# Two attention blocks on eight cores: ScalarE sums the third output block, and the results leave in another order

### Which function is being tuned?

```python
out = jnp.einsum('bchw,oc->bohw', out, w_out) + b_out[None, :, None, None]
return x + group_norm(out, gn2_w, gn2_b)      # 8 groups of 32 channels, eps 1e-5
```

### What does the change do?

ScalarE makes the channel sums of block (1,0) with two passes that accumulate along the row (the value, and its square), scaled, with the bias inside. VectorE runs `bn_stats` on the three other blocks. The group matmul of half 1 becomes four matmuls into one PSUM tile: bias columns with epsilon, the statistics of block (1,1) at half weight, ScalarE's sums, and the cross terms of mean and bias. GpSimd prepares the bias columns and the half-weight matrix early. In the final part, chunk 0 of each half is scaled and summed by VectorE and offset by ScalarE; chunk 1 is scaled by ScalarE and summed by GpSimd (half 0) or VectorE (half 1). ScalarE stores block (1,0) itself; SyncE stores (0,0), (0,1) and (1,1).

```diff
@@ sync
-            for h in range(CH):
-                for j in range(NJ):
-
-                    sp.wait_ge(result_ready[h][j], 1)
-                    sp.dma_start(out[h, :, chunk(j)], result[:, h, chunk(j)]).then_inc(stored, 16)
+            for h, j in ((0, 0), (0, 1), (1, 1)):
+
+                sp.wait_ge(result_ready[h][j], 1)
+                sp.dma_start(out[h, :, chunk(j)], result[:, h, chunk(j)]).then_inc(stored, 16)
@@ tensor
-            for h in range(CH):
-                average_eps(O, h)
-            for h in range(CH):
-                group_average(O, h)
+            average_eps(O, 0)
+            pe.wait_ge(o_bias_ready, 6)
+            pe.wait_ge(avg_half_ready, 1)
+            pe.matmul(gn_ps[O, 1], lhsT=avg_half[:, :], rhs=bias_cols[:, :], start=True, stop=False)
+            group_average(O, 0)
+            pe.wait_ge(gn_stats[O][1], 2)
+            pe.matmul(gn_ps[O, 1][:, MEAN:SQUARE + 1], lhsT=avg_half[:, :], rhs=gn_chan[:, O, 1, 0:2], start=False, stop=False)
+
+            pe.wait_ge(o_sums_ready, 3)
+            pe.matmul(gn_ps[O, 1], lhsT=avg[GROUP_YO][:, :], rhs=o_sums[:, :], start=False, stop=False)
+            pe.wait_ge(o_cross_ready, 2)
+            pe.matmul(gn_ps[O, 1][:, SQUARE:NEG_MEAN + 1], lhsT=avg_half[:, :], rhs=o_cross[:, :],
+                      start=False, stop=True).then_inc(gn_grouped[O][1], 1)
@@ vector
-            def first_half_sum(j):
-                dve.wait_ge(o_scaled, j + 1)
-                dve.tensor_tensor(result[:, 0, chunk(j)], result[:, 0, chunk(j)], ys[:, 0, chunk(j)], ALU.add).then_inc(result_ready[0][j], 1)
+            def last_cross():
+
+                mean = gn_chan[:, O, 1, 0:1]
+                dve.wait_ge(gn_stats[O][1], 2)
+                dve.wait_ge(o_bias_ready, 6)
+                dve.scalar_tensor_tensor(o_cross[:, 0:1], mean, two_bias[:, :], mean, ALU.add, ALU.mult).then_inc(o_cross_ready, 1)
+                dve.tensor_scalar(o_cross[:, 1:2], mean, -1.0, None, ALU.mult).then_inc(o_cross_ready, 1)
+
+            def scaled_sum(h):
+                dve.wait_ge(gn_ready[O][h], 2)
+                dve.scalar_tensor_tensor(result[:, h, chunk(0)], o_bank(h, 0), gn_scale[:, O, h:h + 1], ys[:, h, chunk(0)],
+                                         ALU.mult, ALU.add).then_inc(o_summed, 1)
 
             for j in range(NJ):
                 o_statistics(0, j)
             aggregate(O, 0)
-            o_statistics(1, 0)
             moments(O, 0)
             o_statistics(1, 1)
             group_variance(O, 0)
-            aggregate(O, 1)
-            moments(O, 1)
+            dve.wait_ge(gn_stats[O][1], 1)
+            dve.bn_aggr(gn_chan[:, O, 1, 0:2], gn_raw[:, O, 1, 1:2, :]).then_inc(gn_stats[O][1], 1)
+            last_cross()
             dve.wait_ge(out_base_ready, 1)
             affine(O, 0)
             group_variance(O, 1)
-            first_half_sum(0)
+            scaled_sum(0)
             affine(O, 1)
-
-            dve.wait_ge(gn_ready[O][1], 2)
-            dve.scalar_tensor_tensor(result[:, 1, chunk(0)], o_bank(1, 0), gn_scale[:, O, 1:2], ys[:, 1, chunk(0)], ALU.mult, ALU.add).then_inc(o_summed, 1)
-            dve.wait_ge(o_scaled, NJ + 1)
+            scaled_sum(1)
+            dve.wait_ge(o_scaled, 2)
             dve.tensor_tensor(result[:, 1, chunk(1)], result[:, 1, chunk(1)], ys[:, 1, chunk(1)], ALU.add).then_inc(result_ready[1][1], 1)
@@ scalar
-            act.wait_ge(gn_ready[O][0], 2)
-            for j in range(NJ):
-                act.activation(result[:, 0, chunk(j)], o_bank(0, j), ACT.Identity, scale=gn_scale[:, O, 0:1], bias=gn_off[:, O, 0:1]).then_inc(o_scaled, 1)
-            act.wait_ge(gn_ready[O][1], 2)
-            act.activation(result[:, 1, chunk(1)], o_bank(1, 1), ACT.Identity, scale=gn_scale[:, O, 1:2], bias=gn_off[:, O, 1:2]).then_inc(o_scaled, 1)
-            act.wait_ge(o_summed, 1)
-            act.activation(result[:, 1, chunk(0)], result[:, 1, chunk(0)], ACT.Identity, bias=gn_off[:, O, 1:2]).then_inc(result_ready[1][0], 1)
+            def o_sum(column, func, scale):
+
+                act.activation(sum_scratch[:, column, :], o_bank(1, 0), func, scale=scale, bias=sum_bias[:, column:column + 1],
+                               accum_out=o_sums[:, column:column + 1]).then_inc(o_sums_ready, 1)
+
+            def o_scale(h):
+                act.wait_ge(gn_ready[O][h], 2)
+                act.activation(result[:, h, chunk(1)], o_bank(h, 1), ACT.Identity, scale=gn_scale[:, O, h:h + 1],
+                               bias=gn_off[:, O, h:h + 1]).then_inc(o_scaled, 1)
+
+            def o_offset(h):
+                act.wait_ge(o_summed, h + 1)
+                act.activation(result[:, h, chunk(0)], result[:, h, chunk(0)], ACT.Identity, bias=gn_off[:, O, h:h + 1]).then_inc(result_ready[h][0], 1)
+
+            act.wait_ge(o_bias_ready, 6)
+            act.wait_ge(o_mm, 3)
+            o_sum(MEAN, ACT.Identity, 1.0 / N)
+            o_sum(SQUARE, ACT.Square, 1.0 / 32)
+            act.wait_ge(o_sums_ready, 1)
+            act.activation(o_sums[:, NEG_MEAN:NEG_MEAN + 1], o_sums[:, MEAN:MEAN + 1], ACT.Copy, scale=-1.0).then_inc(o_sums_ready, 1)
+            o_scale(0)
+            o_offset(0)
+            o_scale(1)
+            o_offset(1)
+            act.wait_ge(result_ready[1][0], 1)
+            act.dma_start(out[1, :, chunk(0)], result[:, 1, chunk(0)]).then_inc(stored, 16)
@@ gpsimd
+            pool.wait_ge(avg_yo_ready, 1)
+            pool.tensor_scalar(avg_half[:, :], avg[GROUP_YO][:, :], 0.5, None, ALU.mult).then_inc(avg_half_ready, 1)
+            pool.wait_ge(vecs_loaded, 16)
+            bias = vecs[:, V_BO, 1:2]
+            pool.tensor_copy(bias_cols[:, MEAN:MEAN + 1], bias).then_inc(o_bias_ready, 1)
...
-            pool.wait_ge(o_scaled, 2)
+            pool.wait_ge(o_scaled, 1)
             pool.tensor_tensor(result[:, 0, chunk(1)], result[:, 0, chunk(1)], ys[:, 0, chunk(1)], ALU.add).then_inc(result_ready[0][1], 1)
```

More of the change, by code:

```diff
@@ L63, in two_attention_blocks @@
         avg = {GROUP_X: sb("avg_x", [P, P]), GROUP_YO: sb("avg_yo", [P, P])}
+        avg_half = sb("avg_half", [P, P])
         half_neg = sb("half_neg", [P, 1])
@@ L119, in two_attention_blocks @@
         result = sb("result", [P, CH, N])
+        bias_cols = sb("bias_cols", [P, 3])
+        two_bias = sb("two_bias", [P, 1])
+        sum_bias = sb("sum_bias", [P, 2])
+        o_sums = sb("o_sums", [P, 3])
+        sum_scratch = sb("sum_scratch", [P, 2, BANK])
+        o_cross = sb("o_cross", [P, 2])
         gn_raw = sb("gn_raw", [P, 3, CH, NJ, 6])
@@ L184, in two_attention_blocks @@
         y_bias_ready, out_base_ready = sem("y_bias_ready"), sem("out_base_ready")
+        avg_half_ready, o_bias_step, o_bias_ready = sem("avg_half_ready"), sem("o_bias_step"), sem("o_bias_ready")
+        o_sums_ready, o_cross_ready = sem("o_sums_ready"), sem("o_cross_ready")
         q1_mm, kv_mm, ctx_mm, n_mm, o_mm = (sem(s) for s in ("q1_mm", "kv_mm", "ctx_mm", "n_mm", "o_mm"))
@@ L986, in _ @@
                                pattern=[[-1, P]], channel_multiplier=1).then_inc(ident_ready, 1)
+            pool.wait_ge(avg_yo_ready, 1)
[3 more added lines that the diff above has]
+            pool.tensor_copy(bias_cols[:, MEAN:MEAN + 1], bias).then_inc(o_bias_ready, 1)
+            pool.tensor_scalar(bias_cols[:, NEG_MEAN:NEG_MEAN + 1], bias, -1.0, None, ALU.mult).then_inc(o_bias_ready, 1)
+            pool.tensor_scalar(two_bias[:, :], bias, 2.0, None, ALU.mult).then_inc(o_bias_ready, 1)
+            pool.tensor_scalar(sum_bias[:, MEAN:MEAN + 1], bias, 1.0 / N, None, ALU.mult).then_inc(o_bias_ready, 1)
+            pool.tensor_scalar(sum_bias[:, SQUARE:SQUARE + 1], bias, 1.0 / 32, None, ALU.mult).then_inc(o_bias_ready, 1)
+            pool.tensor_tensor(bias_cols[:, SQUARE:SQUARE + 1], bias, bias, ALU.mult).then_inc(o_bias_step, 1)
+            pool.wait_ge(o_bias_step, 1)
+            pool.tensor_scalar(bias_cols[:, SQUARE:SQUARE + 1], bias_cols[:, SQUARE:SQUARE + 1], 2.0 * EPS, None, ALU.add).then_inc(o_bias_ready, 1)
             for c in range(CH):
```

### What did one profiled run look like?

How to read it: one execution, slowest core, us unless ns; L and a number is a source line. 1 busy time by engine, 2 the same in 40 slices (tenths; PEclk the granted TensorE clock), 3 DMA queues, 4 the chain that set the end, 5 groups by cost and what they waited for, 6 DMA issues and landing times.

```text
span 76.9 us, 1619 instructions; the slowest of 8 cores (75.2 to 76.9 us)
## 1 busy us (share of the span) xinstructions
PE 63.8 (83%) x645; PEld 53.1 (69%) x645; DVE 47.4 (62%) x126; ACT 31.2 (41%) x58; POOL 22.9 (30%) x37
## 2 busy tenths in 40 slices
PE   0795999999999879999999999999998989943000
PEld 0773778987999747787887998999984548832000
DVE  0129696359942232756797275998998942997910
ACT  3422170223979100743183061399966312006800
POOL 6460251620002960000306200009883610013600
PEclk9999999999999999999999999999999999995555
DMA  0979998100000000000000000000000000000374
GB/s 7 244 102 261 285 378 289 75 0 0 9 0 0 9 0 0 0 9 0 4 0 0 0 0 0 0 0 0 9 0 4 0 9 0 0 0 0 136 267 143
DMA packets 2167, 4.30 MB, mean 56 GB/s; under 512 B 368, under 2 KB 368, under 8 KB 2160
## 3 DMA queue, kind: packets, MB, share of 16 engines
q1 hardware_dynamic: 2016, 4.20, 18.7%
q10 hardware_dynamic: 144, 0.01, 0.1%
HBM read 3.15 MB, written 1.05 MB: 55 GB/s over the span
## 4 chain that ended last, share of the span: by engine, by line
PE 70%; DVE 12%; DMA 6%; ACT 3%; issue 2%; POOL 1%; SPq 0%; DVEq 0%
PE psum L465 16%; PE psum L242 8%; PE psum L407 8%; PE psum L289 8%; DMA xs<-x 6%; DVE gn_raw L561 4%; PE psum L355 4%; PE psum L362 3%; PE psum L381 3%; PE psum L239 2%; PE psum L441 2%; PE psum L454 2%; PE psum L317 2%; PE psum L486 2%; PE psum L230 2%
## 5 line engine op out<-in xcount | busy, mean ns | idle before, releaser
L964 POOL TENSOR_TENSOR gn_rstd<-gn_var,half_neg 128x1 f32<-128x1 f32 x6 | 3.3, 552 | 24.0 <-DVE gn_var L583 24.0
L465 PE MATMUL psum<-w_hi,yn_hi 128*128 128x256 f32 x32 | 9.4, 293 | 0.0
L465 PE MATMUL psum<-w_hi,yn_lo 128*128 128x256 f32 x32 | 9.0, 282 | 0.0
L465 PE MATMUL psum<-w_lo,yn_hi 128*128 128x256 f32 x32 | 9.0, 281 | 0.0
L561 DVE BATCH_NORM_STATS2 gn_raw<-psum 128x6 f32<-128x512 f32 x8 | 5.5, 690 | 1.8 <-PE psum L407 1.0
L465 PEld LDWEIGHTS psum<-w_hi,yn_hi 128*128 128x128 f32 x32 | 6.0, 188 | 0.2
L989 POOL TENSOR_TENSOR w_lo<-w,w_hi 128x768 fp32r<-128x768 f32 x2 | 3.6, 1810 | 8.5 <-ACT w_hi L860 8.5
L465 PEld LDWEIGHTS psum<-w_lo,yn_hi 128*128 128x128 f32 x32 | 6.1, 189 | 0.0
L465 PEld LDWEIGHTS psum<-w_hi,yn_lo 128*128 128x128 f32 x32 | 6.0, 187 | 0.0
L561 DVE BATCH_NORM_STATS2 gn_raw<-xs 128x6 f32<-128x512 f32 x4 | 2.7, 688 | 5.0 <-DMA xs<-x 5.0
L1003 POOL TENSOR_TENSOR k<-k_exp,k_rsum 128x256 f32<-128x256 f32 (+1 forms) x6 | 4.9, 818 | 2.6 <-DVE k_rsum L760 2.5
(11 more groups left out here) (136 smaller groups left out, 174.6 us busy)
## 6 DMA issues: line engine op xcount, KB each, us to landing
xs<-x SPq DMA_DIRECT2D x4, 256.0 KB, 5.6
out<-result SPq DMA_DIRECT2D x4, 256.0 KB, 2.8
w<-w_qkv SPq DMA_DIRECT2D x1, 768.0 KB, 9.2
w<-w_kv SPq DMA_DIRECT2D x2, 256.0 KB, 6.8
w0q<-w_q SPq DMA_DIRECT2D x1, 256.0 KB, 7.5
p<-w_proj SPq DMA_DIRECT2D x1, 256.0 KB, 7.5
wo<-w_out SPq DMA_DIRECT2D x1, 256.0 KB, 8.9
vecs<-vectors ACTq DMA_DIRECT2D x1, 8.0 KB, 2.9
```

Source lines behind the costliest of these rows:

```text
L465: mm = pe.matmul(kv_bank(g, t), lhsT=y_part[:, c, tile(t)], rhs=w_part[:, c, g * KV:(g + 1) * KV], start=c == 0 and t % 2 == 0 and y_part ...
L964: pool.tensor_tensor(gn_rstd[:, s, c:c + 1], gn_var[:, s, c:c + 1], half_neg[:, :], ALU.pow).then_inc(gn_rstd_ready[s][c], 1)
```

### What were the times without the change?

| what | value |
|---|---|
| median of 3 runs (lowest, highest) | 79.01 us (78.83, 79.05) |
| the profiled execution's own time | 78.58 us |
| its span on the slowest core | 76.9 us |
| spans of the 8 cores | 75.2 to 76.9 us |
| busy: PE, DVE, ACT, POOL | 63.8, 47.4, 31.2, 22.9 us |

### What happened to the run time?

Faster: a run takes 0.53% less time than it did.

The changed kernel takes 78.72 us (median of 14 runs) against 79.0 us for the kernel before (14 runs). The ratio is 0.9947, 95% interval 0.9921 to 0.9973: about 0.42 us (0.0053 x 79.0) faster.

What follows compares the result with a forecast made beforehand. The prediction took VectorE as the limit after the last output matmuls, until 73.2 us, followed by the stores. Gains of 0.1 + 0.25, about 0.35 us, gave 78.65 us, range 78.2 to 79.1.

Steps and rivals of the forecast that it cites:

- the two terms of the sum: At the kernel's end: last offset and last sum about 0.1 us earlier, plus 0.25 us gained in the stores.
- ScalarE's sums are off the path: Third block's statistics: ScalarE's two passes, accumulator reads and a copy end near 68.6 us, within its 5.8 us wait.
- both variances come earlier: Last group norm: first variance starts about 0.3 us earlier; second comes near 69.7 us against 70.18.
- The last results: Final affine and sums: last offset and last sum end near 73.0 to 73.1 us, against 73.07 and 73.21.
- The stores' gain: Final stores: with one of the last two on ScalarE's queue, both issue near 73.1 us; 0.25 of 0.4 us counted.
- The table load: ScalarE's square pass needs its own function table (1.28 us load); kernel about 79.5 us; chance of slower 0.14.

### Why the total was right and two of its steps were not

The forecast was 78.65 us with a gain of 0.35 us; measured were 78.72 us and, by the ratio, a gain of 0.42 us. That the two agree is luck: of the two terms of the sum one came out with the other sign, and the other came from a cause that the prediction does not have.

**The main cause.** The kernel is faster because block (0,1) is finished and its store issued 0.94 us earlier, so that its transfer no longer stands close ahead of the last two. The store is issued 4.94 us after the first aggregate of the last group norm instead of 5.88, which is 1.61 us ahead of the next store instead of 0.41. When that one store alone was moved forward in the kernel before (the block leaving without its residual, all engines working as before), the time from the first aggregate to the end fell from 10.03 to 9.62 us, median of the eight cores, and the kernel took 0.9956 of the time before (0.9899 to 1.0013: the time to the end shows the gain, while the interval of the whole time includes 1). When the store was held back in the changed kernel to 0.69 us ahead of the next, the last packet of data ended at 8.93 us against 8.91: it is the close spacing that costs. In the three kernels where this store was issued 0.39 to 0.41 us ahead of the next, the last packet ended 2.81 to 2.88 us after the issue of the first of the last two stores; in the six others 2.36 to 2.50 us. The change wins 0.48 us there and loses 0.26 us, since the last two stores are issued later: the last packet ends at 8.91 us instead of 9.13, and the time to the end falls from 10.03 to 9.81 us. That is near the lower end of what the ratio allows (0.21 to 0.62 us).

The block is early for two reasons. ScalarE scales it first, and its sum on GpSimd no longer waits for two passes of ScalarE. It then begins when GpSimd has done its power for the second half, which hangs on the second variance: at 3.58 us instead of 4.55. With VectorE's four-block statistics put back under the new final part it began at 4.05 us on most cores, so each reason brought about half.

**ScalarE's sums are off the path, and both variances come earlier: right.** ScalarE's copy ends 1.57 us after the first aggregate, VectorE's cross terms at 2.09 us. The first variance moved from 1.66 to 1.28 us (0.3 us forecast, 0.38 measured), the second from 3.37 to 2.69 us on core 0 and from 3.17 us on most cores (about half a microsecond forecast, 0.48 to 0.68 measured). With VectorE's four-block statistics put back under the new final part, the kernel took 1.0064 of the time before (1.0009 to 1.0119), so without these earlier variances there is no gain.

**The last results, forecast about 0.1 us earlier: wrong.** They end 0.12 us (VectorE) and 0.26 us (ScalarE) later. The step counted no wait at the second half's scale, an operation of 0.15 us before. It took 1.14 us, since GpSimd's 1.26 us sum, which the prediction does not mention, had begun 0.13 us ahead of it, and VectorE's operation, with two operands in SBUF, waited to its end. Written with one SBUF operand and a column as scalar, the same values took 0.21 us within GpSimd's sum, the last results came 0.6 to 0.7 us earlier, and the kernel took 0.9922 of the time before (0.986 to 0.9983). The Trainium skill ("SBUF — State Buffer", section "Who interferes with whom") says that a VectorE instruction with two SBUF inputs contends with a GpSimd instruction that reads SBUF, that one with at most one SBUF input outside the 2-port modes does not, that the shared pair of ports is an exclusive lock, and that issue order decides who blocks. The traces agree: 1.14 us for the operation with two inputs that began second, 0.21 us for the one with one, and an end within 0.02 us of GpSimd's. VectorE's scaled sum, with one operand in PSUM, took 0.75 us beside the same GpSimd sum before the change. The wait could have been foreseen: the row of VectorE's last sum shows 0.83 us in the trace before, where it begins 0.29 us ahead of the end of GpSimd's sum, and 0.69 us after the change, where GpSimd is idle.

**The stores' gain, forecast as 0.25 us because two queues issue the last two together: wrong in its reason.** With all four stores back in one queue the kernel still took 0.9943 of the time before (0.9904 to 0.9983), and the second queue alone, in the kernel before, gave 0.999 (0.9963 to 1.0017). A block's transfer lasts 0.68 us at the 385 GB/s that the last stores reach, the issue of the next is ready after 0.4 us, so the second of two stores waits for the DMA engines and not for its queue. With one queue or two, the last packet ended at 8.91 us. The step should have asked which transfer stands ahead, not which issue; the store that moved the end, that of block (0,1), has no term in it. The Trainium skill ("DMA: Bandwidth & Descriptors", section "Issuing engines are not separate DMA queues") says the same in general: transfers started by several engines run on the same 16 DMA engines, and only the time to start them is saved. The two ratios here agree.

**The table load: a rival that did not come.** The trace after has the one load that the trace before has, at the start; the square pass took 0.68 us.

**Where the rest of the gain went.** Two effects pull against each other. Moving GpSimd's sum behind the second scale frees VectorE (last results 0.56 and 0.72 us earlier) but sends block (0,1) late, and the kernel stays at 0.9951 of the time before (0.9903 to 1.0). Only with the early store and the free VectorE together does the time to the end fall to 9.20 us.

**What stays open.** At 0.4 us of spacing, a wait for the transfer ahead explains about 0.28 us (0.68 less 0.4) of the 0.45 to 0.5 us lost; the remainder goes with a fall of the rate on some cores (to 258 GB/s and less) and with a few late packets on others, and these runs do not tell why. Nor do they tell why the time from the last packet to the end lies anywhere between 0.72 and 1.34 us over the cores of the nine kernels.

### What carries over to other kernels?

At the end of a kernel, place the stores by their transfers: a block that leaves late, close ahead of the last ones, delays them, here by half a microsecond at a spacing of 0.4 us, and a second queue did not help two stores that share the same DMA engines. When GpSimd gets a large operation on SBUF, look for the small VectorE operations that will fall into it: one of 0.15 us with two SBUF operands became 1.14 us here, and rewriting it with a column as scalar removed the wait. Check what a freed engine triggers next; here the earlier sum was both the gain and the new wait.

### What was not expected of the hardware?

A VectorE operation that falls into GpSimd's sum does not wait with all of its time. It ended after that sum by its own duration less about 0.14 us: the scale (0.15 us alone) 0.02 us after it, VectorE's last sum (0.69 us alone) 0.55 us after it, both in the kernel before and with GpSimd's sum moved behind the second scale. So the last sum lost 0.14 us where it began 0.29 us ahead of GpSimd's end, and 0.05 us where it began 0.19 us ahead.

Three stores of 256 KB did not always run at the rate of one. In the kernel before, with stores issued at 5.88, 6.29 and 6.75 us, four of eight cores fell to between 213 and 303 GB/s in some quarter microsecond near the end, where the others kept to about 385. With the first of the three held back to 5.87 us in the changed kernel and the others at 6.55 us, no core fell, though the three transfers followed each other without a gap. In three further kernels two cores of eight fell as well, to between 229 and 320 GB/s.
